# A recurrent image kernel: residual additions of stage 2 as identity products on TensorE

## The edit

In stage 2 the residual is laid out in the order of the PSUM bank and TensorE adds it by a second fp32 matmul with the identity, into the same bank. ScalarE adds the bias and takes each bank out in one operation of 512 columns into the skewed image. VectorE keeps the statistics, and aggregates them after each image. The ring is released by ScalarE. All loops are unrolled. Three smaller edits: for narrow diagonals (next one of 11 to 72 pixels) of stage 3 the high half of h is written as an fp16 product directly, ahead of the fp32 product, where it was rounded from the fp32 product; the first clearing of `h_rows` goes from VectorE to GpSimd; the identity stays in SBUF from stage 1.

```diff
--- before.py
+++ after.py
@@ stage 2, sync engine @@
+            for n in range(B * CHUNKS):
+                b, chunk = divmod(n, CHUNKS)
+                s = n % RING
+                if n >= RING:
+                    sp.wait_ge(by_scalar, 2 * (n - RING + 1))
+                sp.dma_start(h_in[s][:], conv[:, chunk * CHUNK:(chunk + 1) * CHUNK, b, :]).then_inc(h_loaded[s], 16)
+                sp.dma_start(x_in[s][:], x_res[b, :, chunk * CHUNK * TILES:(chunk + 1) * CHUNK * TILES]
+                             ).then_inc(x_loaded[s], 16)
@@ tensor engine @@
+                for half in range(2):
+                    bank = (2 * n + half) % BANKS
+                    if n >= 2:
+                        pe.wait_ge(by_scalar, 2 * (n - 2) + half + 1)
+                    pe.matmul(ps[bank][:], w_plain[:], by_row(h_in[s][:, 2 * half:2 * half + 2, :]),
+                              start=True, stop=False)
+                    if half == 0:
+                        pe.wait_ge(x_loaded[s], 16 * (n // RING + 1))
+                    pe.matmul(ps[bank][:], keep["eye"][:], x_in[s][:, half * 2 * TILES:(half + 1) * 2 * TILES],
+                              start=False, stop=True).then_inc(y_and_x, 1)
@@ scalar engine @@
+                if chunk == 0 and b >= IMAGES:
+                    act.wait_ge(stored[image], 16 * 4 * (b // IMAGES))
+                    act.wait_ge(image_stats, b - IMAGES + 1)
+                for half in [0, 1]:
+                    act.wait_ge(y_and_x, 2 * n + half + 1)
+                    act.activation(target(b, chunk, half).rearrange("p u j t -> p u (j t)"),
+                                   ps[(2 * n + half) % BANKS][:].rearrange("p (u m) -> p u m", u=NT),
+                                   ACT.Identity, bias=bias[:, 0:1]).then_inc(by_scalar, 1)
@@ vector engine @@
-                                op = dve.scalar_tensor_tensor(
-                                    out=out, in0=ps[unit % BANKS][:, j * TILES:(j + 1) * TILES].rearrange(
-                                        "p (u t) -> p u t", t=NT),
-                                    scalar=bias[:, 0:1],
-                                    in1=x_in[s][:, at:at + TILES].rearrange("p (u t) -> p u t", t=NT),
-                                    op0=ALU.add, op1=ALU.add)
+                for half in range(2):
+                    dve.wait_ge(by_scalar, 2 * n + half + 1)
+                    op = bank_stats(b, chunk, half)
+                if chunk == CHUNKS - 1:
+                    op.then_inc(image_stats, 1)
+                    aggregate(b)
@@ stage 3 @@
+        def rounded_product(k):
+            return steps[k][0] + 1 < DIAGS and not summed(k)
-            for t in (cell[0], cell[1], h_split[0], h_split[1], hsum, h_rows[0], h_rows[1]):
+            for t in (cell[0], cell[1], h_split[0], h_split[1], hsum):
                 dve.memset(t[:], 0.0)
@@ gpsimd @@
+            for s in range(H_SLOTS):
+                pool.memset(h_rows[s][:], 0.0).then_inc(h_cleared, 1)
@@ vector engine, h_and_its_high @@
+                o, t = packed(gates[k % 2][:, 3], k), packed(tanh_c[k % 2], k)
                 dve.wait_ge(act_done, A_STEP * k + A_TANH)
+                if rounded_product(k):
+                    dve.tensor_tensor(h_split[d % 2][:, 0, b0:b1, here], o, t, ALU.mult).then_inc(h_done, 1)
...
-                dve.tensor_tensor(h_here(k), packed(gates[k % 2][:, 3], k), packed(tanh_c[k % 2], k),
-                                  ALU.mult).then_inc(h_done, 1)
-                if d + 1 < DIAGS:
-                    dve.wait_ge(h_done, H_STEP * k + H_OUT)
+                dve.tensor_tensor(h_here(k), o, t, ALU.mult).then_inc(h_done, 1)
+                if d + 1 < DIAGS and not rounded_product(k):
+                    dve.wait_ge(h_done, h_at(k))
                     dve.tensor_scalar(h_split[d % 2][:, 0, b0:b1, here], h_here(k), GRID, GRID,
                                       ALU.add, ALU.subtract).then_inc(h_done, 1)
```

More of the change, by code:

```diff
@@ L88, in kept_buffers @@
         "w_bias": sb("gate_w_bias", [P, NSIG * P], BF16),
+        "eye": sb("eye", [P, P]),
     }
@@ L120, in stage1 @@
         w_max = sb("w_max", [P, 4])
-        eye = sb("eye", [P, P])
+        eye = keep["eye"]
         max_diag = sb("max_diag", [P, P])
@@ L529, in stage2 @@
         y_done = sem("y_done")
-        y_used = sem("y_used")
+        y_and_x = sem("y_and_x")
+        by_vector = sem("by_vector")
+        by_scalar = sem("by_scalar")
+        bias_ready = sem("bias_ready")
         folded = sem("folded")
+        image_stats = sem("image_stats")
+        image_aggr = sem("image_aggr")
         stat_ps = sem("stat_ps")
@@ L538, in stage2, with by_row @@
         block = ctx.enter_context(nc.Block())
-        GRANT = 2 * RING
         IMAGES = 2
-        TURNS = B // IMAGES
+        def by_row(pair):
+            return pair.rearrange("p j (u t) -> p u j t", t=NT)
         def patches_before(chunk):
@@ L546, in stage2, with target @@
         PATCHES = patches_before(CHUNKS)
+        def target(b, chunk, half):
+            i, j = chunk // 2, chunk % 2 * CHUNK + 2 * half
+            start = (i + j) * HW + i
+            rows = skewed[b % IMAGES][:, start:start + HW * HW].rearrange("p (u r t i) -> p u r t i", r=T, t=NT, i=T)
+            return rows[:, :, 0:2, :, 0]
         @block.sync
@@ L573, in _ @@
             pe.matmul(small_ps[:, 0:1], w_plain[:], eps_col[:], start=True, stop=True).then_inc(bias_ps, 1)
[L574 to L587, removed]
+            for n in range(B * CHUNKS):
+                b, chunk = divmod(n, CHUNKS)
+                s = n % RING
+                if corner_phases(chunk) is None:
+                    pe.wait_ge(h_loaded[s], 16 * (n // RING + 1))
+                else:
+                    pe.wait_ge(patched, b * PATCHES + patches_before(chunk) + 1)
+                for half in range(2):
[8 more added lines that the diff above has]
+                              start=False, stop=True).then_inc(y_and_x, 1)
             pe.wait_ge(stat_step, 1)
@@ L597, in _ @@
             pool.wait_ge(factor_ready, 1)
[L598 to L615, removed]
+            for n in range(B * CHUNKS):
+                b, chunk = divmod(n, CHUNKS)
+                s = n % RING
+                phases = corner_phases(chunk)
+                if phases is None:
+                    continue
+                hold(pool, h_loaded[s], 16 * (n // RING + 1), held)
+                th, row, j0, col, count, tw = phases
+                k = 2 * (b * PATCHES + patches_before(chunk))
+                cell = h_in[s][:, j0:j0 + count, (th + tw) % NT * NT + th]
+                fac = factor[:, row, col:col + count, b]
+                pool.tensor_scalar(cell, cell, SCAN_EPS, None, ALU.add).then_inc(patch, 1)
+                pool.wait_ge(patch, k + 1)
+                pool.tensor_tensor(cell, cell, fac, ALU.mult).then_inc(patch, 1)
+                hold(pool, patch, k + 2, held)
+                pool.tensor_scalar(cell, cell, SCAN_EPS, None, ALU.subtract).then_inc(patched, 1)
             pool.wait_ge(var_ready, 1)
@@ L629, in _ @@
             act.activation(cc[:], a, ACT.Sigmoid, scale=-1.0).then_inc(corner_sig, 1)
-            for b in range(B):
+            act.wait_ge(bias_ready, 1)
+            for n in range(B * CHUNKS):
+                b, chunk = divmod(n, CHUNKS)
                 image = b % IMAGES
-                act.wait_ge(y_used, GRANT + (b + 1) * UNITS)
+                if chunk == 0 and b >= IMAGES:
[6 more added lines that the diff above has]
+                                   ACT.Identity, bias=bias[:, 0:1]).then_inc(by_scalar, 1)
+                if chunk + 1 < CHUNKS:
+                    continue
+                act.wait_ge(by_scalar, 2 * (n + 1))
                 rows = skewed[image][:, 0:(HW + T - 1) * HW].rearrange("p (r t i) -> p r t i", t=NT, i=T)
@@ L645, in _ @@
             for image, images in enumerate((2, 1)):
-                act.wait_ge(stored[image], 16 * 4 * (images + 1))
+                act.wait_ge(stored[image], 16 * 4 * images)
         @block.vector
@@ L656, in chain @@
                 dve.wait_ge(prep, steps[0])
-            dve.sem_inc(y_used, GRANT)
-            for image in range(IMAGES):
-                dve.sem_inc(stored[image], 16 * 4)
             dve.memset(eps_col[:], SCAN_EPS)
@@ L688, in _ @@
             dve.wait_ge(bias_ps, 1)
[L689 to L716, removed]
-                                op = dve.scalar_tensor_tensor(
-                                    out=out, in0=ps[unit % BANKS][:, j * TILES:(j + 1) * TILES].rearrange(
-                                        "p (u t) -> p u t", t=NT),
-                                    scalar=bias[:, 0:1],
-                                    in1=x_in[s][:, at:at + TILES].rearrange("p (u t) -> p u t", t=NT),
-                                    op0=ALU.add, op1=ALU.add)
[L723 to L734, removed]
```

(43 more changed lines are left out.)

## The computation

```python
x = x + conv_ref(gn(x), ...)        # ends in: h_final @ W_out + b_out
x = x + lstm_ref(gn(x), ...)        # per pixel, h_u above, h_l to the left:
    f0 = sigmoid(pf0 + h_u @ uf0);  f1 = sigmoid(pf1 + h_l @ uf1)
    it = sigmoid(pi + (h_u + h_l) @ ui);  ot = sigmoid(po + (h_u + h_l) @ uo)
    cp = tanh(pc + (h_u + h_l) @ uc)
    c = f0 * c_u + f1 * c_l + it * cp;  h = ot * tanh(c)
```

## The kernel as it stood

| | before |
|---|---|
| median of 3 runs | 2134.61 us (2134.59 to 2135.82) |
| profiled execution: its own time / span | 2133.91 / 2132.1 us |
| VectorE busy | 1802.6 us, 85% |
| TensorE busy | 1807.2 us, 85% |
| ScalarE busy | 1161.6 us, 54% |
| GpSimd busy | 287.5 us, 13% |
| stretch 540 to 560 us (stage 2): VectorE / TensorE busy | 20.00 / 12.93 us, granted clock 0.91, DMA share 0.76, 266 GB/s |
| stretch 600 to 620 us (stage 2): VectorE / TensorE busy | 7.52 / 0.46 us, granted clock 0.61, DMA share 1.01, 416 GB/s |
| stretch 900 to 940 us (stage 3): VectorE / TensorE busy | 31.57 / 29.33 us, granted clock 0.96 |
| ScalarE, line 274 (stage 1), one operation of 1,024 columns out of PSUM | 1019 ns |

### Profiler output for the unedited kernel

How to read it: one execution, slowest core, us unless ns; L and a number is a source line. 1 busy time by engine, 2 the same in 40 slices (tenths; PEclk the granted TensorE clock), 3 DMA queues, 4 the chain that set the end, 5 groups by cost and what they waited for, 6 DMA issues and landing times.

```text
span 2132.1 us, 51085 instructions
## 1 busy us (share of the span) xinstructions
PE 1807.2 (85%) x20317; PEld 1346.7 (63%) x20317; DVE 1802.6 (85%) x5257; ACT 1161.6 (54%) x2377; POOL 287.5 (13%) x384
## 2 busy tenths in 40 slices
PE   6999999994654643779998999999999999999874
PEld 3444444441111111678998889988899888999763
DVE  4999998984978878688889999999999999888874
ACT  2677676664000001566766666666666666666653
POOL 3344343431111100000000000000000000000000
PEclk9999999997977876699999999999999999999985
DMA  7767767643798895864554433332233334335445
GB/s 298 283 256 276 271 257 287 229 182 140 268 353 326 293 354 165 171 114 91 100 94 96 97 78 81 80 77 57 53 68 68 65 72 86 63 68 92 75 69 110
DMA packets 214616, 333.71 MB, mean 157 GB/s; under 512 B 133745, under 2 KB 170993, under 8 KB 208241
## 3 DMA queue, kind: packets, MB, share of 16 engines
q1 hardware_dynamic: 195760, 238.51, 33.8%
q0 software_dynamic: 16896, 66.85, 17.1%
q10 hardware_dynamic: 1728, 25.17, 2.8%
HBM read 187.69 MB, written 133.96 MB: 151 GB/s over the span
## 4 chain that ended last, share of the span: by engine, by line
DVE 41%; PE 9%; ACT 7%; issue 3%; POOL 0%; DVEq 0%; ACTq 0%
PE gates_ps L954 8%; DVE kept L1062 7%; ACT tanh_c L1039 6%; DVE h_rows L1094 6%; DVE cell L1080 6%; DVE h_split L1107 5%; DVE h_split L1098 5%; DVE kept_sum L1067 4%; DVE new L1073 4%; DVE hsum L1117 3%; ACT gates L1028 1%; PE gates_ps L961 1%; POOL h_rows L923 0%; DVE h_rows L1049 0%; ACT cand L1031 0%
## 5 line engine op out<-in xcount | busy, mean ns | idle before, releaser
L954 PE MATMUL gates_ps<-x_split,gate_w_split 128*128 128x26 f16 (+48 forms) x7350 | 524.8, 222 | 3.3 <-issue 3.3
L954 PE MATMUL gates_ps<-h_split,gate_w_split 128*128 128x28 f16 (+46 forms) x7422 | 445.0, 210 | 66.5 <-DVE h_split L1098 59.5
L238 PE MATMUL conv_ps<-x_in,toep 128*128 128x512 f32 x1024 | 458.3, 601 | 9.2 <-POOL x_in L217 8.5
L954 PEld LDWEIGHTS gates_ps<-x_split,gate_w_split 128*128 128x128 f16 x7350 | 458.0, 98 | 9.1 <-issue 3.6
L954 PEld LDWEIGHTS gates_ps<-h_split,gate_w_split 128*128 128x128 f16 x7422 | 373.4, 98 | 92.1 <-DVE h_split L1098 80.0
L1039 ACT ACTIVATE tanh_c<-cell 128x36 f32<-128x36 f32 (+31 forms) x490 | 155.0, 316 | 409.4 <-DVE cell L1080 406.6
L1028 ACT ACTIVATE gates<-gates_ps,ps_scale 128x144 f32<-128x144 f32 (+31 forms) x490 | 339.9, 694 | 53.5 <-PE gates_ps L954 49.4
L238 PEld LDWEIGHTS conv_ps<-x_in,toep 128*128 128x128 f32 x1024 | 189.8, 190 | 231.2 <-issue 218.6
L586 PE MATMUL y_ps<-h_in,w_plain 128*128 128x512 f32 x256 | 168.5, 768 | 126.1 <-POOL h_in L615 67.8
L954 PE MATMUL gates_ps<-hsum,gate_w_split 128*128 128x154 f16 (+60 forms) x2169 | 219.4, 245 | 28.3 <-DVE hsum L1117 22.9
L1062 DVE TENSOR_TENSOR kept<-gates,cell 128x72 f32<-128x72 f32 (+31 forms) x490 | 211.3, 431 | 26.7 <-ACT gates L1028 24.4
(11 more groups left out here) (105 smaller groups left out, 1949.4 us busy)
## 6 DMA issues: line engine op xcount, KB each, us to landing
x_in<-x_tiles SPq DMA_DIRECT2D x32, 2312.0 KB, 8.6
out<-h_rows POOLq DMA_DIRECT2D x31, 2048.0 KB, 14.2
conv_scratch<-soft SPq DMA_DIRECT2D x32, 1024.0 KB, 5.0
h_in<-conv_scratch SPq DMA_DIRECT2D x64, 512.0 KB, 3.6
xr_in<-x_res SPq DMA_DIRECT2D x64, 512.0 KB, 4.4
toep<-toeplitz SPq DMA_DIRECT2D x32, 512.0 KB, 9.5
out<-skewed ACTq DMA_DIRECT2D x8, 2048.0 KB, 17.3
out<-skewed_last ACTq DMA_DIRECT2D x4, 2048.0 KB, 17.4
```

Of the source, the lines that this page charges most:

```text
L238: mm = pe.matmul(conv_ps[m % CONV_RING][:, bb * TILES:(bb + 2) * TILES], toep[g % SLOTS][:, c, right, :], rhs, start=(right == 0), stop=(r ...
L954: return pe.matmul(gate_ps[g], w_split[:, w_half, part, GATES.index(g), :], rhs, start=start, stop=stop, skip_group_check=True)
```

## Expected

The prediction took stage 2 as bound by VectorE outside stores before and by DMA after the change, and stage 3's narrow diagonals by VectorE's chain. It summed 2134.6 - 41 - 5 - 1 to about 2088 us, range 2065 to 2110 us.

## Timing with the edit

The kernel now needs 1.8% less time.

The kernel after takes 2096.76 us (median of 4 runs, 2095.63 to 2097.27), before 2134.6 us (4 runs): a ratio of 0.9822, 95% interval 0.9805 to 0.9839, so 37.8 us less. VectorE is busy 1671.1 us (before 1802.6), TensorE 1866.0 (1807.2), ScalarE 1310.8 (1161.6).

The account below looks back on a forecast made before the run.

Parts of the forecast that it names:

- three terms: Whole kernel: stage 2 minus 41 us, clearings in stage 3 minus 5 us, product rounded at once counted as minus 1.
- the product rounded at once: Stage 3, narrow diagonals: TensorE freed about 0.2 us earlier, VectorE operation count unchanged; zero to minus 3 us.
- a second fp32 product per bank: Stage 2, TensorE: 0.45 us each at high clock, about 115 us for the stage, 230 us at half clock.
- stage 2's term: Stage 2 with its additions off VectorE: DMA sets the limit, 272 us against 313, so minus 41 us.
- The tail: End of stage 2: shrinks, as VectorE no longer works off four chunks alone and aggregates once instead of four times.
- The starvation at the stores: Stage 2 before: time not bound by VectorE is starvation while stores hold DMA; loads and stores together about 265 us.
- ScalarE's eviction: Stage 2: 128 evictions of 512 columns at an estimated 0.6 us each, near 80 us, so not the limit.
- The clearing moved to GpSimd: Start of stage 3: two 3.47 us clearings and 0.8 us gaps leave VectorE; first rows must land; minus 5 us.
- The way to the other side: Stage 2 at 2.5 us per bank, 320 us, plus costlier rounded products in stage 3: 2145 us; slower 0.04.

Follow-up runs that it names:

- stage 2's part alone: The changed kernel with all of stage 3 as it was before (clearing on VectorE, high half rounded from the fp32 product): 2112.25 us, ratio 0.9883 against before.

## Looking back

### Why the prediction held in its sum and missed in its terms

The prediction said 2088 us within 2065 to 2110, and 2096.8 us was measured. Direction and range held. Of its three terms only one had its size: stage 2 was put 19 us too high and the product rounded at once some 8 us too low, and that the two errors partly cancelled was luck. The chances were too sure: with the line at 2% a ratio of 0.9822 counts as the same, to which the prediction gave 0.02 against 0.94 for faster, though its own range reached up to 2110 us, 1.2% below before.

The main cause of the 37.8 us is that stage 2's additions left VectorE, and the pace per PSUM bank went from VectorE's 1.96 us to TensorE's 1.72 us. With stage 3 put back as it was, the kernel still gained 25.3 us of the 37.8. That TensorE sets the new pace was shown by taking one of its two products away, which made the kernel 40 us faster again, and by halving the loads, which left the pace at 12 banks in 20 us. That VectorE set the old one is read from the trace of before, where it is busy 20.00 of 20 us between the stores; the unrolling of the loops was not tested by itself.

**The step that failed: a second fp32 product per bank was priced at 458.3/1024 = 0.45 us, and from that price the prediction said "None of these is then the limit: DMA is."** The price was the busy time of stage 1's matmuls over the number of their records. An fp32 product of 512 columns leaves two records: stage 2 has 128 banks and 256 records of `y_ps` before, and even the small product with 4 columns has two. A product costs 0.86 us at full clock, two per bank 1.72 us, and the stage's 256 products 220 us, where the prediction had 115 us (and 230 us for half clock, which is nearly what full clock takes). TensorE, not DMA, was the new limit. The Trainium skill ("FP8 and Floating Point Precision", TensorE Precision Notes) lists true FP32 as 4 passes through the array; 4 x 512 columns at 2.4 GHz would be an estimated 0.85 us, and the trace agrees with 0.86 us.

**The size of stage 2's term: minus 41 us predicted, minus 22.4 us in the traces (1.4 of it ahead of the first product).** Against TensorE's pace the gain per bank is 0.24 us, 31 us in 128 banks, less some 10 us for the banks that TensorE makes at a granted clock of 0.50 behind its waits, less 4 us of longer waits at the stores. That leaves 17 us, where 18.0 were measured between the first product and the last statistics; 1.4 us ahead of them and 3.0 us behind make up the rest. Two other sizes in this step were off and did not decide the sum. VectorE was thought busy for 283 us of the stage before, added up from groups whose records overlap; it was busy 252 us. DMA was thought to need 266 us for the stage, by its busy share; with one product per bank the stage went through all loads and stores in 236.7 us from first to last product, 245 us from the first load's issue, so that figure was at least 20 us too high, and DMA is not the pace between the stores. The tail was foreseen rightly: last statistics to stage 3 went from 7.9 to 4.9 us, with one aggregation at the end instead of four. The starvation at the stores was taken as shared bandwidth; it is nearly a stop. While an image is stored its queue has 87.5% of the DMA time. TensorE waited 46.5 us in three places for that, and 41.9 us even with half the loads.

**ScalarE's eviction at an estimated 0.6 us: it took 1.19 us for 512 columns.** The estimate scaled from 1.02 us for 1,024 columns of a sigmoid on 64 partitions written side by side; here every value goes 32 bytes behind the last. That the stride is the cause is likely (a sigmoid of 728 columns out of PSUM on 128 partitions, written nearly side by side, takes 0.85 us in stage 3), but no run changed it alone. It cost nothing, as TensorE's 1.72 us is longer. The next bottleneck after TensorE would still be DMA at 1.33 us, with ScalarE at 1.19 us close behind.

**The clearing moved to GpSimd: minus 5 us predicted, minus 5.5 us in the traces** up to the first tanh, and for the reason given: VectorE then waits for the first rows to land. About 3 us were given back some 20 us later at the third block of rows, whose load had not landed, which the prediction did not see.

**The product rounded at once: zero to minus 3 us predicted, about minus 12 us along the narrow diagonals (minus 9.1 net).** The chain was read rightly, it does run through VectorE from one tanh to the next. The error was to count operations. Before, the high half needed the fp32 product and the low half needed the high: two starts that wait, 0.24 and 0.23 us at 46 columns. After, the two products don't need each other, and the second starts 0.12 us behind the first. That is 0.11 us in such a step, over the narrow ones that VectorE bounds. With a wait put between the two products and nothing else changed, 2115.9 us were measured, where stage 2's part alone took 2112.3: all of the gain was gone, though TensorE still had the high half early. So TensorE's earlier start was not the source. The fp16 product also costs more than the rounding that it replaces, 61.2 against 51.2 us over its 247 steps. With the wait that showed as a loss of 6 us on before over the narrow diagonals, so the freed start is worth about 18 us there and the net gain is 12. Wide diagonals, where TensorE is busy throughout, did not move.

**The way to the other side**, TensorE at half clock for the whole of stage 2, came only in part: between the stores the granted clock was 1.00, and it was 0.50 for the first 3.6 us of the stage and behind each of the three waits at the stores (0.66 on average in 600 to 620 us). Since TensorE is now the slowest engine, that cost the 10 us above.

### What to carry to other kernels

Before a price is taken as busy time over a count, check what one instruction leaves in the count: here the loop had 128 products and the row said x256. When work moves to another engine, the gain is the distance between the old engine's pace and the new slowest one's, so price every engine per unit, DMA too, and look for the unit's second limit. An engine that becomes the slowest also brings its own slow stretches into the time, as TensorE did here behind each wait. On a chain that runs in one engine count the starts that wait for the operation before, not the operations, and order independent ones next to each other.

### What the runs showed of the hardware that was not expected

- VectorE starts an operation that waits for nothing 0.12 us behind the last (46 columns, each recorded as 0.20 us), and one that waits for the last 0.24 us behind it, even where it needs none of its data, as the run with the added wait showed. The Trainium skill ("VectorE: DVE Perf Modes", The DRAIN you can't avoid) says of 8 chained copies that a semaphore after each costs nothing extra; for operations as short as these the trace shows otherwise, 0.12 us each.
- An fp16 product of two fp32 inputs lasts longer than the rounding of one to fp16: 0.21 against 0.19 us at 46 columns, 61.2 against 51.2 us over 247 steps.
- ScalarE writing 512 fp32 values 32 bytes apart takes 1.19 us, where 1,024 side by side on 64 partitions took 1.02 us.
- TensorE's granted clock was 0.50 behind each wait of 15 us, and the first bank there took 3.57 us instead of 1.72.
- The DMA share can pass 1: the same 16 DMA engines moved 378 GB/s of loads at a share of 1.06, and 302 GB/s at 0.87. A share of 0.87 left more room than 13%.
- Stores of 14.4 KB packets took 87.5% of the DMA time against loads of 1.3 KB packets; a 512 KB load then needed 18.3 us instead of 3.7.
